# The skip term of a selective scan as a diagonal matmul, with the gate multiplied on VectorE

**Profiler page.** One profiled execution on the slowest core, in us unless ns is written; L12 is line 12 of the kernel. 1 busy time (PEld: TensorE's weight loads), 2 busy tenths in 40 slices (PEclk: granted clock), 3 DMA queues, 4 the chain that ended last, 5 costly groups with the idle time before them and its releaser, 6 DMA issues. The chain is left out here.

```text
span 17449.9 us, 148892 instructions
## 1 busy us (share of the span) xinstructions
PE 13544.6 (78%) x45110; PEld 5743.3 (33%) x45110; DVE 13762.1 (79%) x16228; ACT 9153.4 (52%) x14169; POOL 10810.3 (62%) x6179
## 2 busy tenths in 40 slices
PE   6777787777787777887777877778877778777786
PEld 3333333333333333333333333333333333333332
DVE  4888877888877888778877788887788777888875
ACT  4555555555555555555555555555555555555553
POOL 3666655666656666556666566665566665666655
PEclk8888888888888888888888888888888888888887
DMA  1121111212111211112121112111121211121111
GB/s 51 61 68 64 65 62 57 69 63 69 63 61 61 69 63 63 63 57 69 63 68 62 61 61 68 64 63 63 59 68 64 68 62 61 62 67 64 63 64 47
DMA packets 393264, 1100.01 MB, mean 63 GB/s; under 512 B 59507, under 2 KB 116597, under 8 KB 392231
## 3 DMA queue, kind: packets, MB, share of 16 engines
q1 hardware_dynamic: 392361, 1089.18, 19.2%
HBM read 930.35 MB, written 46.33 MB: 56 GB/s over the span
## 5 line engine op out<-in xcount | busy, mean ns | idle before, releaser
L813 POOL TENSOR_TENSOR hs<-hs,cc 128x1024 f32<-128x1024 f32 x3072 | 7285.0, 2372 | 3359.1 <-DVE hs L800 3234.3
L760 PE MATMUL PY<-hs,ident 128*128 128x512 f32 x12288 | 7072.1, 706 | 623.5 <-POOL hs L813 518.5
L777 ACT ACTIVATE da<-dt,neg_a 128x512 f32<-128x512 f32 x6144 | 4198.8, 715 | 5281.2 <-DVE hs L800 4431.4
L760 PEld LDWEIGHTS PY<-hs,ident 128*128 128x128 f32 x12288 | 2649.5, 222 | 3593.1 <-issue 2547.7
L787 DVE TENSOR_TENSOR PD<-u,PBB 128x512 f32<-128x512 f32 x3072 | 2125.9, 692 | 1128.1 <-PE PBB L750 952.7
L750 PE MATMUL PBB<-bc_s,sel 96*128 96x512 bf16 x3072 | 1305.5, 427 | 1665.3 <-DVE hs L800 1456.2
L788 DVE TENSOR_TENSOR PBB<-u,PBB 128x512 f32<-128x512 f32 x3072 | 2113.4, 688 | 0.0
L809 POOL COPY carry<-hs 128x2 f32<-128x2 f32 x1536 | 339.0, 221 | 2798.6 <-DVE hs L800 2798.6
L800 DVE TENSOR_TENSOR_SCAN hs<-da,carry,PD 128x512 f32<-128x512 f32 x1536 | 1955.3, 1273 | 2.9
L800 DVE TENSOR_TENSOR_SCAN hs<-da,carry,PBB 128x512 f32<-128x512 f32 x1536 | 1924.8, 1253 | 0.0
L800 DVE TENSOR_TENSOR_SCAN hs<-da,PD 128x512 f32<-128x512 f32 x1536 | 1860.3, 1211 | 3.7 <-ACT da L777 0.7
(11 more groups left out here) (214 smaller groups left out, 16652.8 us busy)
## 6 DMA issues: line engine op xcount, KB each, us to landing
cc<-c_rows SPq DMA_DIRECT2D x1536, 512.0 KB, 3.7
work<-f_rows SPq DMA_DIRECT2D x396, 256.0 KB, 4.0
work<-xp SPq DMA_DIRECT2D x396, 54.0 KB, 1.9
f_rows<-work SPq DMA_DIRECT2D x33, 416.0 KB
st<-xn SPq DMA_DIRECT2D x99, 128.0 KB, 2.4
x_back<-x_kept SPq DMA_DIRECT2D x33, 384.0 KB, 4.4
f_rows<-work SPq DMA_DIRECT2D x33, 384.0 KB
sq<-zc SPq DMA_DIRECT2D x396, 32.0 KB, 1.9
```

The lines of the kernel that those rows point to most:

```text
L760: ins = nc.tensor.matmul(PY[:, t, :], ident[:], hs[:, n % NH, t, :], start=(s == 0), stop=(s == DS - 1))
L777: nc.scalar.activation(da[:, n % NS, t, :], dt[:, t, half(hf)], ACT.Exp, scale=neg_a[:, t, s:s + 1]) \
L813: nc.gpsimd.tensor_tensor(hs[:, n % NH], hs[:, n % NH], cc[:, q % NC, n % PER].unsqueeze(1).broadcast_to([128, DT_T, HALF]), ALU.mult).the ...
```

**Timings so far.**

| | before |
|---|---|
| time, median of 3 runs | 17449.07 us (17426.14 to 17457.33) |
| the profiled execution, its time and its span | 17451.69 us, 17449.9 us |
| TensorE matmuls busy | 13544.6 us, 78% |
| VectorE busy | 13762.1 us, 79% |
| ScalarE busy | 9153.4 us, 52% |
| GpSimd busy | 10810.3 us, 62% |
| granted TensorE clock | 0.857 of full speed |

**Task.**

```python
def step(h, inp):
    dt_t, B_t, C_t, x_t = inp
    h = h * jnp.exp(dt_t[..., None] * A) + (dt_t * x_t)[..., None] * B_t[:, None, :]
    return (h, jnp.einsum('nds,ns->nd', h, C_t))
_, ys = jax.lax.scan(step, h0, ...)
y = ys.transpose(1, 0, 2) + xc * D
y = y * jax.nn.silu(z)
return y @ out_proj_W.T
```

**Change tried.** A new constant `d_diag` holds D as two diagonal 128 x 128 matrices. At a unit's first step TensorE starts the sum in `PY` with `d_diag` times `xc`. At the unit's end one VectorE instruction over 128 x 1024 multiplies `sz` by `PY` into `yz`; the two VectorE instructions of the skip and GpSimd's gate are gone. TensorE's wait for `PY` to be read is now the signal of that product. Six small L3 tiles move into the shared `work` tile to make room.

```diff
+        d_diag = sb("d_diag", [128, DT_T, 128])
...
             if s == 0 and n:
-                pe.wait_ge(S("scan_y_left"), n // DS)
+                pe.wait_ge(S("scan_yz"), n // DS)
+                pe.wait_ge(S("prep_xc"), n // DS)
+            if s == 0:
+                for t in range(DT_T):
+                    nc.tensor.matmul(PY[:, t, :], d_diag[:, t, :], xc[:, t, half(hf)], start=True, stop=False)
             for t in range(DT_T):
-                ins = nc.tensor.matmul(PY[:, t, :], ident[:], hs[:, n % NH, t, :], start=(s == 0), stop=(s == DS - 1))
+                ins = nc.tensor.matmul(PY[:, t, :], ident[:], hs[:, n % NH, t, :], start=False, stop=(s == DS - 1))
...
-            for t in range(DT_T):
-                ins = nc.vector.scalar_tensor_tensor(yz[:, t, :], xc[:, t, half(hf)], dcols[:, 1, t:t + 1], PY[:, t, :],
-                                                     ALU.mult, ALU.add)
-            ins.then_inc(S("scan_y_left"), 1)
-
-        def scan_pool_gate(pool, k):
-            pool.wait_ge(S("scan_y_left"), k + 1)
-            nc.gpsimd.tensor_tensor(yz[:], yz[:], sz[:, :, half(k % 2)], ALU.mult).then_inc(S("scan_yz"), 1)
+            nc.vector.tensor_tensor(yz[:], sz[:, :, half(hf)], PY[:], ALU.mult).then_inc(S("scan_yz"), 1)
...
-                if unit_end(n, GATE_LAG) is not None:
-                    scan_pool_gate(pool, unit_end(n, GATE_LAG))
```

More of the change, by code:

```diff
@@ L219, in conv_stack_kernel @@
         q2w = at_work(3872, 128, NB, C)
+        cT, m2T, lg, lg2, at, gw = (at_work(4352 + C * k, C, C) for k in range(6))
         gt = at_work(1792, C, K3 * K3, C)
@@ L234, in conv_stack_kernel @@
             (w_conv[:], a["w_in"]), (w_tap, a["w_tap"]), (w_z[:], a["w_z"]), (w_bcr[:], a["w_bcr"]),
-            (w_dt[C:C + DT_RANK, :], a["w_dt"]), (dcols[:], a["dcols"]), (a_log[:], a["a_log"]),
+            (w_dt[C:C + DT_RANK, :], a["w_dt"]), (dcols[:], a["dcols"]), (d_diag[:], a["d_diag"]), (a_log[:], a["a_log"]),
             (sel_f[:], a["sel"]), (w_out[:], a["w_out"]), (w_proj1[:], a["w_proj1"]), (w_inv[:], a["w_inv"]),
@@ L1445, in layout @@
         "ident": np.eye(128),
+        "d_diag": np.stack([np.diag(d) for d in l1["D"].reshape(DT_T, 128)], 1),
         "center": np.eye(C) - 1.0 / C,
```

**Outcome.** The kernel now needs 1.2% less time.

| | before | after |
|---|---|---|
| time, median of 3 runs | 17449.07 us | 17215.40 us (17214.46 to 17266.24) |
| span of the profiled execution | 17449.9 us | 17213.6 us |
| TensorE matmuls busy | 13544.6 us | 13747.9 us |
| VectorE busy | 13762.1 us | 13729.4 us |
| GpSimd busy | 10810.3 us | 10381.1 us |

The kernel is faster: the ratio is 0.9878, with a 95% interval of 0.9847 to 0.9909, 234 us less by the medians.

The account below looks back on a forecast made before the run. No engine was taken as full: VectorE carries the scan and idles mainly when TensorE is late, stopped at unit ends by GpSimd's gate. Gains 40 + 80 + 120 - 30 = 210 us gave 17,240 us, range 17,100 to 17,370.

Parts of the forecast that it names:

- The ends of the passes: At the end of each of 32 passes, 2.34 us of gate and a handover go: about 2.5 us each, 80 us.
- The waits for the projection inside the passes: VectorE's waits at unit ends other than pass ends, some 175 us, should nearly vanish; 120 us counted as gain.
- The step that failed: At a unit's end the change takes GpSimd out of the chain; the sum has no term for GpSimd's freed work.
- VectorE's shorter instruction: At each of 192 unit ends, VectorE's 1.41 us pair becomes one instruction: 0.2 us less each, about 40 us.
- The diagonal matmuls: On TensorE, 1.88 us per unit, 360 us over 192 units, mostly fitting into former idle time; 30 us charged.
- The rival: Two thirds of 360 us delay broadcasts, gains partly kept: some 80 us lost, about 17,530 us; chance of slower 0.04.

**Why the prediction was right, and where its terms were off.**

The prediction was 17,240 us with a range of 17,100 to 17,370 us, and the kernel took 17215.40 us, 0.9878 of the time before (0.9847 to 0.9909). The main cause is the one that it named: at a unit's end GpSimd's product of the gate no longer stands between VectorE and TensorE's projection. With GpSimd's gate put back and the skip term left on TensorE, the kernel took 17453.21 us, so the whole gain of 234 us went with it. TensorE's higher granted clock is not the cause, as with the gate put back it was 0.866, close to the 0.869 of the changed kernel. Of the 234 us, 64 us by the medians come back if GpSimd is only given a product of nearly the same length, outside the chain; the larger part is the chain. The terms of the sum:

- **The ends of the passes were to give 80 us.** They gave 109 us: from VectorE's first instruction there to the next pass it was 9.30 us before and is 5.88 us now, in the mean of 32 passes. The term counted the gate and a handover alone, and from VectorE's first instruction to the projection 2.60 us went in each pass, or 83 us, with the shorter VectorE instruction in it. What it lacked is the projection itself, which took 2.71 us before and takes 1.90 us now, in the mean, or 26 us in all: in 30 of the 32 passes it had run at a lowered clock, and now it does in none. With the gate put back in the last unit of each pass alone the kernel took 17351.45 us, 136 us more; 87 us of that lie at the ends themselves, and where the rest comes from is not settled.
- **The waits for the projection inside the passes were to give 120 us of some 175 us.** They all went: VectorE's total fell from 351.1 us to 66.1 us, and the rest stands at the ends of passes. Inside the passes 183 us of waits were gone, as the kernel with the two GpSimd instructions swapped shows, in which only the ends' 168.5 us were left. But the time inside the passes fell by 120 us, with the shorter instruction and the diagonal matmuls in it, for which the sum had 120 + 40 - 30 = 130 us. That these are so near is partly luck, as two things that the sum did not have work against each other. More waits went than were counted, and new ones came: VectorE's wait for the DMA with the involution's result, which GpSimd sums up, grew from 99.0 us to 138.4 us.
- **The step that failed is the one that saw in GpSimd's product nothing but a link of the chain**: its freed work of 451 us was given no price. With an unused product of 2.1 us put on GpSimd at the same place, out of the chain, the kernel took 17279.19 us, 64 us more than the changed one by the medians, though the runs of the two overlap. The loss lay between the ends of units 3 and 5, where the involution's sums nearly fill GpSimd. VectorE's wait for their result was then 180.7 us, and in each of these kernels VectorE's add of that result started 8.9 us after GpSimd's last sum, in the mean of the passes. So what delays GpSimd there delays the pass.
- **VectorE's shorter instruction was to give 40 us.** The pair took 1.41 us, the single product takes 1.22 us, 0.19 us in each of 192 units, or 36 us. What it gives in time was not measured alone; with GpSimd kept in the chain, it and the diagonal matmuls together changed the time by 4 us.
- **The diagonal matmuls were to cost 30 us.** They cost 43 us: without them the kernel took 17172.14 us. They are 407 us of work, where 360 us had been reckoned. The sum's reason was that they fill time in which TensorE had stood at the gate, and that idle time did go, from 511.3 us to 42.0 us. But they also came with a higher granted clock, 0.869 against 0.856 without them, so that they raised TensorE's busy time by only 146 us. How much of the low cost is due to which was not parted.
- **The rival, that two thirds of the diagonal matmuls come through as later broadcasts,** did not happen: VectorE's wait for the broadcast of B was 952.7 us and is 955.6 us. Nor did a part of that wait go with the stop at the gate, which the prediction took it to follow.

In the kernel before, the gate simply put ahead of the other GpSimd product brought 86 us with no other change: 17361.72 us. Waits for the projection fell by twice as much there, but VectorE's wait for the DMA with the involution's result grew from 99.0 us to 210.4 us. And the gate moved to VectorE behind the two skip instructions, without the diagonal matmuls, took 17549.92 us, 1.0054 of before. The waits for the projection were as short as with the whole change, so it is the move of the skip term to TensorE, at 43 us, that makes room on VectorE for the gate.

The Trainium skill bears on the two lengths. Its page "VectorE: DVE Perf Modes", in the section on the TRN2 errata, gives an fp32 add of two tensors of N elements as (N + 151)/0.96 ns, which for 1024 elements is an estimate of 1224 ns; the trace agrees for products too, with 1220 ns where one operand comes from PSUM and 1225 ns where both come from SBUF. The page "GPSIMD Engine Reference", section "Engine selection", calls GpSimd about twice as slow for elementwise work on two inputs; the trace agrees, with 2352 ns for the gate there against 1220 ns on VectorE.

One thing stays open: the stretch from the end of unit 1 to that of unit 2 is 41 us longer after the change. It is 41 to 53 us longer in every other variant too, the reordered one with nothing moved to TensorE among them (53 us), except the one with a third VectorE instruction, where it is 145 us longer. In the changed kernel 30 us of it is a wait of VectorE there for ScalarE at a normalisation in L0, which went from 14.3 us to 44.6 us in all; why ScalarE is later there is not shown.

**What to carry to other kernels.**

A short operation on a side engine costs its place in a chain: read the bracket before its consumer, add the work queued ahead of it on the same engine, and look for the stretches where that engine is nearly full, since there its load is paid as well. When work moves to the engine that carries the kernel, make room on it first; here the same move of the gate was worth 234 us with the skip term on the engine that had been waiting, and lost 101 us without. Before moving anything, try the order in the side engine's stream: 86 us lay in swapping two blocks of lines.

**What the runs showed of the hardware.**

TensorE's granted clock differed at the ends of the passes. The windows of the projection in one pass, before and then after (stretch, length, busy times of the engines, granted clock, DMA share and GB/s):

```profile
5525.90:5529.20 3.30, 2.84 (x4) 0.42 (x4) 0.14 (x1) 0.00 (x0) 0.16 (x1) 0.66 0.00 0
```

```profile
5454.20:5456.40 2.20, 1.90 (x4) 0.36 (x4) 0.14 (x2) 0.00 (x0) 0.00 (x0) 1.00 0.00 0
```

A granted clock of 1.00 is the level of 2.4 GHz; 0.66 is the mean of a stretch that ran in part at 1.2 GHz. Ahead of the first projection TensorE had stood idle for 3.92 us, ahead of the second for 1.31 us, and these idle times are the same in all 32 passes. Before, 30 of the 32 projections ran at a granted clock of 0.61 to 0.76 and took 2.42 to 3.02 us; the other two had 1.00 and took 1.90 us, after the same 3.92 us of idle time. After, all 32 had 1.00 and took 1.90 us. So the idle time ahead of it does not decide alone. With the gate back on GpSimd in every unit 6 of the 32 ran at a lowered clock after 3.73 us of idle time, and with it back in the last unit alone 18 did after the same 3.73 us. The stretch from VectorE's instruction to the next pass ran from 8.50 us to 9.61 us before, against 5.88 us to 5.97 us after.

More work for TensorE came with a higher clock: with the diagonal matmuls the granted clock over the whole span was 0.866 to 0.871 in three runs, without them 0.855 to 0.856 in four. Their 407 us of matmuls thus raised TensorE's busy time by 146 us.

VectorE's time at a unit's end was dearer than its length: with three instructions there instead of one, and no diagonal matmuls in either kernel, VectorE was busy for 311 us longer, and the kernel took 378 us longer. 47 us of that lie at the ends of passes, where the stretch took 7.34 us instead of 5.88 us.
